# A two-stage attention and mixture-of-experts kernel: down weights read as they are, subtractions taken off POOL, seven blocks read gate and up weights at a register address of PE

## The chip, the cores and the metric

The kernel runs on the 8 cores of one Trainium2 chip, one batch element of 512 tokens by 512 features on each; the cores do not exchange data. The time is device microseconds of the slowest core. A profiled execution records one run; its page is that of the slowest core (core 5).

The engines are called PE (matrix products; PEld is its weight loads), DVE (vector), ACT (scalar functions and copies), POOL (vector work and the indirect DMAs) and SP (plain DMAs).

## The reference, cut to what matters

```python
x = x + tanh(g_xattn) * xattn(layernorm(x), ctx)            # cross attention, 16 heads
h = layernorm(x)
h = h + attention(rmsnorm(h, w_ln1), Wq, Wkva, Wkvb, Wo)     # causal, 16 heads
xn = rmsnorm(h, w_ln2)
shared = (silu(xn @ sWg) * (xn @ sWu)) @ sWd
probs = softmax(xn @ Wgate + expert_bias)                    # 8 experts
p, idx = top_k(probs, 2); p = p / sum(p)
routed = sum_k p[k] * (silu(xn @ Wg[idx[k]]) * (xn @ Wu[idx[k]])) @ Wd[idx[k]]
x = x + tanh(g_ffn) * (h + shared + routed)
```

Gate and up weights are 512 by 256, down weights 256 by 512, all in float32.

## The kernel before, in words

The program is written engine by engine, in straight order: each engine has one list of instructions, and semaphores tie the lists together. Nothing is scheduled by a planner; what stands first in an engine's list runs first.

**Split products.** Nearly every product is made from two rounded parts of each operand: a main part (a copy rounded to fp32r, by ACT) and a rest (the operand less its main part, by DVE or POOL). `split_sum` (L53) and `gate_up` (L1702) sum three products, `TERMS`, for each chunk of the contracted dimension. Only the attention weights' products with the values and with ones (L1437, L1450), the transposes and the small routing products take float32 operands whole.

**Stages.** Cross attention runs to about 130 us of the span, causal attention to about 262 us, and the output projection and the norms to about 276 us. Then comes the shared expert (`wide` for gate and up, `down(t)` for the four tiles of 128 tokens), and beside it the routing: `logits`, four small transposes, a long chain of small DVE instructions (`pick_of`), `ranks` (L1668, L1671, L1673: eleven small float32 products on PE), more small DVE instructions with `hidden_of` between them, and `rows_and_shares` (L1681). The result is `row_at`, which gives each block its rows.

**Blocks.** Routed tokens are packed into 15 blocks (`SLOTS`) of 128 rows: one first block for each of the 8 experts, in the order `ORDER`, and seven extra ones that take what overflows an expert, so the expert of an extra block is known only at run time (`over_from`, read into registers by each engine that needs it, L585, L866, L1286). One block goes so: POOL gathers its rows by an indirect DMA from DRAM (L549); PE turns them (L1690); ACT and DVE split them (L822, L1252); PE multiplies by gate and up weights, 12 products (L1702, in two parts); ACT takes the silu (L829), DVE the product with up (L1259); PE turns that (L1715); ACT and DVE split it (L836, L1263); PE multiplies by the down weights, 6 products (L53); DVE scales by the share (L1272); POOL adds the rows to `out` in DRAM by an indirect DMA (L559). Each scatter waits until the one before has landed, and each gather until the rows two blocks before are turned. The weights of a block are split beside it: gate and up by ACT (L806) and DVE (L1247), down by ACT (L815) and POOL (L541). PE's list is software-pipelined over the blocks: in step i it does the first half of `gate_up(i)`, `turn_hidden(i-1)`, `turn_rows(i+1)`, the second half of `gate_up(i)` and `s_down(i-1)`. POOL's list in step i is `scatter(i-2)`, `gather(i+2)`, `rest_of_down(i)`.

**Other names that the prediction uses.** L1137 is the residual sum over four tiles of `x_tok` on DVE, which stands ahead of the routing chain. L1141 is the rest of the shared expert's down weights. L572 scales `y_norm` on POOL, L575 takes the rest of the first block's gate and up weights there, L566 the rest of the shared expert's hidden values. L854 is the shared silu on ACT. Three of the expert weights' loads (`load_raw` 5, 6, 7) are issued by SP at about 311 us, when the places they overwrite are free; the four stores of `x_tok` to `out` are ACT's, and POOL's first scatter waits for them.

## Time and profile before

| what | us |
|---|---|
| median of three runs (450.4 to 451.26) | 450.96 |
| the profiled execution | 451.08 |
| its span on the slowest core, first to last instruction | 449.3 |
| spans of the eight cores | 446.3 to 449.3 |
| PE busy | 375.6 (84%) |
| DVE busy | 261.5 (58%) |
| POOL busy | 202.9 (45%) |
| ACT busy | 180.7 (40%) |

The profiled execution lies within the three runs' range, and its time is 1.8 us more than its span. A busy share is a mean over stages with different limits, so it says little here: in the attentions PE is nearly always busy, in the blocks it is not. The page also gives the clock granted to PE in each of 40 slices, and the chain of work that ended last, which names for each moment the work that the end of the program depended on.

### The profile page before, as it was taken

Reading aid. Unit: us, or ns where it says so; the run is one execution under the profiler, and the core shown is the slowest. Engines: PE = TensorE matmul, PEld = TensorE weight load, DVE = VectorE, ACT = ScalarE, POOL = GpSimd, SP = SyncE. Lnnn points to the kernel's source line nnn. Section 1 sums busy time; section 2 is a strip of 40 time slices with the busy share of each in tenths; the row PEclk is TensorE's granted clock in tenths of the full one; section 3 lists DMA queues with packets and bytes.
Section 4 is the critical chain, followed back from the end, with each engine's and each line's share of the span. In section 5 each row is a group of like instructions: output and inputs, shape, how many; then the busy total and the mean of one; then the engine's idle time right before and its main releaser. Section 6 shows DMA issues by size and latency. Waiting matters only on the chain.

```text
span 449.3 us, 7153 instructions; the slowest of 8 cores (446.3 to 449.3 us)
## 1 busy us (share of the span) xinstructions
PE 375.6 (84%) x2876; PEld 254.8 (57%) x2876; DVE 261.5 (58%) x445; ACT 180.7 (40%) x266; POOL 202.9 (45%) x192
## 2 busy tenths in 40 slices
PE   3889999999997989999999899696586697596760
PEld 2666653434465867755555476595464575465640
DVE  2565656877268356434554757943383857884830
ACT  2444245655732141233453525212082564463510
POOL 1259700163742333443464328514228566567661
PEclk9899999999998999999999989968897978986896
DMA  8952110020000000064000059302965334334243
GB/s 203 297 181 71 20 75 1 2 74 23 1 0 1 1 1 1 0 205 173 1 2 3 1 145 351 156 29 76 292 240 82 61 49 79 60 53 87 48 49 45
DMA packets 8768, 36.39 MB, mean 81 GB/s; under 512 B 1312, under 2 KB 1312, under 8 KB 6816
## 3 DMA queue, kind: packets, MB, share of 16 engines
q1 hardware_dynamic: 3744, 25.18, 17.5%
q0 software_dynamic: 3600, 8.14, 10.7%
q10 hardware_dynamic: 1392, 2.62, 1.5%
q8 instruction: 23, 0.38, 0.4%
q14 instruction: 9, 0.07, 0.1%
HBM read 29.39 MB, written 6.55 MB: 80 GB/s over the span
## 4 chain that ended last, share of the span: by engine, by line
PE 55%; DVE 13%; DMA 10%; issue 7%; POOL 6%; ACT 5%; ACTq 1%; DVEq 1%; POOLq 0%; SPq 0%
PE banks L53 15%; PE banks L1355 10%; PE banks L1363 7%; DMA v<-rows_of_y,row_at 6%; PE banks L1450 5%; PE banks L1437 5%; PE banks L1459 4%; PE banks L1702 3%; DMA out<-sums,row_at 3%; DVE arena L1247 3%; DVE x_tok L1137 2%; DMA stage<-in_ctx 2%; POOL out L559 2%; ACT arena L806 1%; PE banks L1690 1%
## 5 line engine op out<-in xcount | busy, mean ns | idle before, releaser
L943 DVE TENSOR_REDUCE neg_max<-banks 128x1 f32<-128x512 f32 (+3 forms) x128 | 69.0, 585 | 41.9 <-PE banks L1367 27.0
L686 ACT ACTIVATE prob<-banks 128x1024 f32<-128x1024 f32 (+3 forms) x64 | 54.3, 862 | 66.2 <-PE banks L1355 65.9
L1363 PE MATMUL banks<-qk 32*128 32x512 f32 (+2 forms) x384 | 60.4, 395 | 0.2
L1702 PE MATMUL banks<-arena 128*128 128x512 f32 x180 | 55.0, 447 | 3.4 <-DVE arena L1252 3.4
L1355 PE MATMUL banks<-qk 32*128 32x512 f32 (+2 forms) x384 | 50.4, 392 | 4.5 <-ACT prob L686 1.8
L1247 DVE TENSOR_TENSOR arena<-raws,arena 128x1024 fp32r<-128x1024 f32 x28 | 47.8, 1748 | 6.7 <-ACT arena L806 6.7
L1355 PEld LDWEIGHTS banks<-qk 32*128 32x128 f32 x384 | 27.7, 183 | 38.2 <-issue 20.1
L1702 PEld LDWEIGHTS banks<-arena 128*128 128x128 f32 x180 | 37.1, 214 | 11.9 <-DVE arena L1252 4.3
L53 PE MATMUL banks<-xT,arena 128*128 128x512 f32 (+1 forms) x180 | 41.1, 382 | 1.8 <-ACT v L616 1.1
L541 POOL TENSOR_TENSOR arena<-raws,arena 128x1024 fp32r<-128x1024 f32 x15 | 37.5, 2499 | 10.0 <-ACT arena L815 8.6
L559 POOL DMA_INDIRECT out<-sums,row_at x15 | 23.9, 1590 | 37.3 <-DVE sums L1272 30.1
L1363 PEld LDWEIGHTS banks<-qk 32*128 32x128 f32 x384 | 33.5, 183 | 5.9 <-DVE neg_max L943 3.6
L53 PEld LDWEIGHTS banks<-xT,arena 128*128 128x128 f32 x180 | 31.4, 188 | 9.2 <-ACT v L616 1.9
L471 POOL TENSOR_SCALAR_AFFINE_SELECT prob<-prob 128x256 f32<-128x256 f32 x32 | 13.4, 423 | 43.3 <-ACT prob L686 43.1
L53 PE MATMUL banks<-arena,turned_parts 128*128 128x512 f32 x90 | 29.0, 468 | 3.5 <-issue 2.3
L1690 PE MATMUL banks<-ident,v 128*128 128x128 f32 x60 | 11.2, 317 | 24.7 <-DMA v<-rows_of_y,row_at 24.7
L806 ACT ACTIVATE arena<-raws 128x1024 fp32r<-128x1024 f32 (+2 forms) x29 | 29.9, 1084 | 0.0
L1437 PE MATMUL banks<-prob,v 128*32 128x512 f32 (+3 forms) x256 | 29.4, 531 | 0.0
L1450 PE MATMUL banks<-prob,ones 128*32 128x512 f32 (+3 forms) x256 | 29.3, 534 | 0.0
L1459 PE MATMUL banks<-arena,oT 128*128 128x512 f32 x96 | 24.8, 412 | 2.9 <-DVE oT L988 2.9
L53 PEld LDWEIGHTS banks<-arena,turned_parts 128*128 128x128 f32 x90 | 21.2, 239 | 10.0 <-issue 2.5
L822 ACT ACTIVATE arena<-banks 128x512 fp32r<-128x512 f32 x15 | 9.0, 598 | 43.6 <-PE banks L1690 34.6
(219 smaller groups left out, 690.3 us busy)
## 6 DMA issues: line engine op xcount, KB each, us to landing
raws<-in_experts SPq DMA_DIRECT2D x8, 1536.0 KB, 16.1
stage<-in_Wq SPq DMA_DIRECT2D x2, 1024.0 KB, 5.6
stage<-in_ctx SPq DMA_DIRECT2D x2, 512.0 KB, 6.6
...
```

What stands on the lines that cost most here:

```text
L53: last = pe.matmul(out, stationary(a, k), moving(b, k), start=(n == 0), stop=(n == 3 * len(chunks) - 1))
L541: nc.gpsimd.tensor_tensor(w[:, 1, GU:WE], raw[:, GU:WE], w[:, 0, GU:WE].bitcast(F32), ALU.subtract).then_inc(s_d_rest, 1)
L686: nc.scalar.activation(prob[:, k % 2, 2 * p:2 * p + 2, q0:], banks[:, 2 * p:2 * p + 2, at:at + T - q0], ACT.Exp, scale=(D2 if causal else ...
L806: nc.scalar.activation(w[:, 0, at], raw[:, at], ACT.Copy).then_inc(s_gu_main, 1)
L943: nc.vector.tensor_reduce(neg_max_of[:, h:h + 1, t], bank[at][:, 0:(t + 1) * P if causal else T], AX_X, ALU.max, negate=True).then_inc(s.m ...
L1247: nc.vector.tensor_tensor(w[:, 1, at], raw[:, at], w[:, 0, at].bitcast(F32), ALU.subtract).then_inc(s_gu_rest, 1)
L1355: return pe.matmul(to, *terms[n], start=(n == 0), stop=(n == len(terms) - 1))
L1363: return pe.matmul(to[:, 0:width], *terms[n], start=(n == 0), stop=(n == len(terms) - 1 and not causal), skip_group_check=causal)
L1437: last = pe.matmul(bank[PV_BANK][head(h), first:], v[:, k, c:c + HD], prob[:, place % 2, h, first:], start=(place == 0), stop=(place == TT ...
L1450: last = pe.matmul(bank[SUM_BANK][head(h), first:], ones[:], prob[:, place % 2, h, first:], start=(place == 0), stop=(place == TT - 1), sk ...
L1459: product = pe.matmul(bank[out_bank[t]], oT[:, a_, g, t * P:(t + 1) * P], w[:, b_, g, :], start=(g == 0 and n == 0), stop=(g == G - 1 and ...
L1702: last = pe.matmul(bank[i % 2], pT[i % 2][:, a_, k], w_[:, b_, 2 * k * I:2 * (k + 1) * I], start=(k == 0 and n == 0), stop=(k == KC - 1 an ...
```

## The change

The stored weights are the same, and so is what is computed. The parts:

- **Down products whole.** `down` and `s_down` multiply float32 by float32, two products for each output tile in place of six; `hidden_main`, `hidden_rest`, `d_main_of`, `rest_of_down`, `s_d_main_of` and `rest_of_hidden` are gone from ACT, POOL and DVE.
- **Extra blocks whole.** For the seven extra blocks `gate_up` multiplies float32 rows (`pT_whole`) by the raw weights, four products in place of twelve, and PE itself forms the address from a register. The register loads of ACT, DVE and POOL are gone; PE has them now, between `turn_rows(0)` and the first `gate_up`. No engine splits weights or rows for these blocks.
- **The first block's gate and up rests** move from POOL (one instruction) to DVE (two halves, placed around the reading of the routing result).
- **The residual sums** on DVE (L1137) move from ahead of the routing to behind it, in front of the sums with the shared expert.
- **Ranks in bfloat16**, counts of zeros and ones: five products in place of eleven.
- **POOL's list**: `gather(i+2)` ahead of `scatter(i-2)`, and no arithmetic in the block loop.
- **Loads**: an expert's weights are loaded in pieces of at most 2048 elements of a row; `load_raw(5)` waits for the shared expert's down products.

```diff
+    spare_b = sb("spare_b", [P, 1280], BF16)
...
-    sT = [turned_parts[:, 512 * n:512 * (n + 1)].rearrange("p (a j c) -> p a j c", a=2, j=IC)
-          for n in range(2)]
+    sT = [v_flat[:, 1024 + I * n:1024 + I * (n + 1)].rearrange("p (j c) -> p j c", j=IC) for n in range(2)]
+    pT_whole = [spare[:, n * C:(n + 1) * C].rearrange("p (k c) -> p k c", k=KC) for n in range(2)]
...
-            sp.dma_start(raw_of(e), w_experts[e + 1]).then_inc(raws_in[e], 16)
+            sp.dma_start(raw_of(e), w_experts[e + 1], max_dma_last_dim=2048).then_inc(raws_in[e], 16)
...
-        sp.wait_ge(hid_rest, 2)
+        sp.wait_ge(down_sum, TT)
...
-        pool.wait_ge(s_gu_main, SEEN + 1)
-        w = expert_w[1]
-        nc.gpsimd.tensor_tensor(w[:, 1, 0:GU], raw_of(ORDER[0])[:, 0:GU], w[:, 0, 0:GU].bitcast(F32),
-                                ALU.subtract).then_inc(s_gu_first, 1)
-        hidden_rest(0)
         pool.wait_ge(y_stored, 16)
         pool.wait_ge(zeros_out, 32)
         pool.wait_ge(rows_ready, SEEN + 1)
         gather(0)
-        hidden_rest(1)
         gather(1)
-        pool.wait_ge(over_ready, SEEN + 1)
-        starts = [nc.gpsimd.value_load(over_from[0:1, n:n + 1], min_val=0, max_val=(E - 1) * WE) for n in range(E - 1)]
         for i in range(SLOTS):
             if i == 2:
                 pool.wait_ge(stored, TT * 16)
+            if i + 2 < SLOTS:
+                gather(i + 2)
             if i >= 2:
                 scatter(i - 2)
-            if i + 2 < SLOTS:
-                if i:
-                    gather(i + 2)
-            if i < E:
-                rest_of_down(i, raw_of(ORDER[i]))
-            else:
-                rest_of_down(i, raws[:, bass.ds(starts[i - E], WE)])
-            if i == 0:
-                gather(2)
...
-        def s_d_main_of(i, raw):
-
-            w = expert_w[(i + 1) % 2]
-            if i == 1:
-                act.wait_ge(down_sum, TT)
-            elif i:
-                act.wait_ge(s_down_sum, SEEN + i - 1)
-            nc.scalar.activation(w[:, 0, GU:WE], raw[:, GU:WE], ACT.Copy).then_inc(s_d_main, 1)
-
         def s_main_of(i):
 
             act.wait_ge(s_turned, SEEN + i + 1)
             if i >= 2:
                 act.wait_ge(s_gu_sum, SEEN + i - 1)
-            nc.scalar.activation(pT[i % 2][:, 0], tiles_of(2 + i % 2), ACT.Copy).then_inc(s_main, 1)
+            to = pT[i % 2][:, 0] if i < E else pT_whole[i % 2]
+            nc.scalar.activation(to, tiles_of(2 + i % 2), ACT.Copy).then_inc(s_main, 1)
...
-        act.wait_ge(over_ready, SEEN + 1)
-        starts = [nc.scalar.value_load(over_from[0:1, n:n + 1], min_val=0, max_val=(E - 1) * WE) for n in range(E - 1)]
-        raw_for = lambda i: raw_of(ORDER[i]) if i < E else raws[:, bass.ds(starts[i - E], WE)]
         for i in range(SLOTS + 1):
             if i:
                 s_silu_of(i - 1)
-            if i and i + 1 < SLOTS:
-                s_gu_mains(i + 1, raw_for(i + 1))
+            if i and i + 1 < E:
+                s_gu_mains(i + 1, raw_of(ORDER[i + 1]))
             if i:
                 sh_main_of(i - 1)
             if i + 1 < SLOTS:
                 s_main_of(i + 1)
-            if 0 < i < SLOTS:
-                s_d_main_of(i, raw_for(i))
...
-        for t in range(TT):
-            nc.vector.scalar_tensor_tensor(out=x_tok[:, t], in0=y[:, t], scalar=tgf[:, 1:2], in1=x_tok[:, t],
-                                           op0=ALU.mult, op1=ALU.add).then_inc(base_ready, 1)
-
-        dve.wait_ge(d_main, 1)
-        nc.vector.tensor_tensor(expert_w[0][:, 1, GU:WE], d_raw, expert_w[0][:, 0, GU:WE].bitcast(F32),
-                                ALU.subtract).then_inc(d_rest, 1)
...
+        rest_of_gu(0, raw_of(ORDER[0]), (0,))
...
+        def shared_sum(t):
+
             dve.wait_ge(down_sum, t + 1)
+            dve.wait_ge(base_ready, TT)
             nc.vector.scalar_tensor_tensor(out=x_tok[:, t], in0=banks[:, 4 + t, :], scalar=tgf[:, 1:2],
                                            in1=x_tok[:, t], op0=ALU.mult, op1=ALU.add).then_inc(added, 1)
+
+        for t in range(TT):
+            nc.vector.scalar_tensor_tensor(out=x_tok[:, t], in0=y[:, t], scalar=tgf[:, 1:2], in1=x_tok[:, t],
+                                           op0=ALU.mult, op1=ALU.add).then_inc(base_ready, 1)
+        shared_sum(0)
+        shared_sum(1)
...
-            if i and i + 1 < SLOTS:
-                rest_of_gu(i + 1, raw_for(i + 1))
+            if i and i + 1 < E:
+                rest_of_gu(i + 1, raw_of(ORDER[i + 1]), (0,))
             if i >= 2:
                 take_rows(i - 2)
-            if i:
-                rest_of_hidden(i - 1)
-            if i + 1 < SLOTS:
+            if i and i + 1 < E:
+                rest_of_gu(i + 1, raw_of(ORDER[i + 1]), (1,))
+            if i + 1 < E:
                 rest_of_rows(i + 1)
         take_rows(SLOTS - 1)
...
-            split_sum(pe, banks[:, 4 + t, :], lambda a_, j: hT[:, a_, j, t * P:(t + 1) * P],
-                      lambda a_, j: w[:, a_, GU + j * C:GU + (j + 1) * C], range(IC)).then_inc(down_sum, 1)
+            for j in range(IC):
+                last = pe.matmul(bank[4 + t], hidden[:, j, t * P:(t + 1) * P], d_raw[:, j * C:(j + 1) * C],
+                                 start=(j == 0), stop=(j == IC - 1))
+            last.then_inc(down_sum, 1)
...
-            one = ones_row[:].bitcast(F32)
-            flat_both = spare[:, 1376:1408]
-            pe.matmul(bank[0][:, 0:TT * E], before_it, flat_both, start=True, stop=False)
-            for t in range(TT - 1):
-                for later in range(t + 1, TT):
-                    pe.matmul(bank[0][:, later * E:(later + 1) * E], one, both[:, t], start=False, stop=(later == TT - 1 and t == TT - 2))
+            pe.matmul(bank[0][:, 0:(TT + 1) * E], strict, both_b, start=True, stop=True)
             for t in range(TT):
-                last = pe.matmul(bank[0][:, TT * E:TT * E + E], one, both[:, t], start=(t == 0), stop=(t == TT - 1))
+                later = TT - t
+                last = pe.matmul(bank[0][:, (t + 1) * E:(TT + 1) * E].rearrange("p (t e) -> p t e", t=later), one_b,
+                                 both[:, t:t + 1].broadcast_to([P, later, E]), start=False, stop=True,
+                                 skip_group_check=True)
...
-            if i:
-                pe.wait_ge(s_gu_rest, SEEN + 2 * i - 1 + part)
-            else:
-                pe.wait_ge(s_gu_first, 1)
+            if i >= E:
+                for k in range(2 * part, 2 * part + 2):
+                    last = pe.matmul(bank[i % 2], pT_whole[i % 2][:, k],
+                                     raws[:, bass.ds(starts[i - E], WE)][:, 2 * k * I:2 * (k + 1) * I],
+                                     start=(k == 0), stop=(k == KC - 1))
+                if part:
+                    last.then_inc(s_gu_sum, 1)
+                return
...
-            pe.wait_ge(sh_rest, SEEN + i + 1)
-            pe.wait_ge(s_d_rest, SEEN + i + 1)
+            raw = raw_of(ORDER[i]) if i < E else raws[:, bass.ds(starts[i - E], WE)]
+            pe.wait_ge(sh_main, SEEN + i + 1)
             if i >= 2:
                 pe.wait_ge(s_taken, SEEN + i - 1)
-            w_ = expert_w[(i + 1) % 2]
-            split_sum(pe, bank[6 + i % 2], lambda a_, j: sT[i % 2][:, a_, j],
-                      lambda b_, j: w_[:, b_, GU + j * C:GU + (j + 1) * C], range(IC)).then_inc(s_down_sum, 1)
+            for j in range(IC):
+                last = pe.matmul(bank[6 + i % 2], sT[i % 2][:, j], raw[:, GU + j * C:GU + (j + 1) * C],
+                                 start=(j == 0), stop=(j == IC - 1))
+            last.then_inc(s_down_sum, 1)
...
-        pe.wait_ge(hid_rest, 1)
-        pe.wait_ge(d_rest, 1)
+        pe.wait_ge(hidden_done, 1)
+        pe.wait_ge(d_in, 16)
         pe.wait_ge(logit_read, 1)
         down(0)
         down(1)
         rows_and_shares()
-        pe.wait_ge(hid_rest, 2)
+        pe.wait_ge(hidden_done, 2)
         down(2)
         down(3)
         turn_rows(0)
+        pe.wait_ge(over_ready, SEEN + 1)
+        starts = [pe.value_load(over_from[0:1, n:n + 1], min_val=0, max_val=(E - 1) * WE) for n in range(E - 1)]
         for i in range(SLOTS + 1):
             if i < SLOTS:
-                pe.wait_ge(s_rest, SEEN + i + 1)
+                if i < E:
+                    pe.wait_ge(s_rest, SEEN + i + 1)
+                else:
+                    pe.wait_ge(s_main, SEEN + i + 1)
```

**DVE, where the causal attention's output has been normalised and the routing begins.** In the rows before, the first is the split of the turned rows, then the residual sums, the rest of the shared down weights, and the first routing instruction (logits plus bias into `sums`):

```order
L1059 TENSOR_TENSOR oT<-banks,oT 128x4x128 x4
L1137 SCALAR_TENSOR_TENSOR x_tok<-stage,tgf,x_tok 128x512 x4
L1141 TENSOR_TENSOR arena<-sums,arena 128x1024
L1165 TENSOR_TENSOR sums<-banks,ebias 128x32
L62 MEMSET waited 128x1
```

The same place of the changed kernel:

```order
L1000 TENSOR_TENSOR oT<-banks,oT 128x4x128 x4
L1107 TENSOR_TENSOR sums<-banks,ebias 128x32
L62 MEMSET waited 128x1
L1111 MAX sums<-sums 128x8 x4
L62 MEMSET waited 128x1
```

The five large instructions between the split and the first routing instruction are gone from here; the four residual sums stand later, behind `over_from`.

**POOL, from the scaling of `y_norm` into the block loop.** Before (`L541` is the subtraction for the down weights):

```order
L572 TENSOR_TENSOR prob<-prob,w_of 128x512 x4
L575 TENSOR_TENSOR arena<-raws,arena 128x2048
L566 TENSOR_TENSOR arena<-prob,arena 128x2x256
L549 DMA v<-rows_of_y,row_at 128x512
L566 TENSOR_TENSOR arena<-prob,arena 128x2x256
L549 DMA v<-rows_of_y,row_at 128x512
```

and in the loop, twice round:

```order
L559 DMA out<-sums,row_at 640x512
L549 DMA v<-rows_of_y,row_at 128x512
L541 TENSOR_TENSOR arena<-raws,arena 128x1024
L559 DMA out<-sums,row_at 640x512
L549 DMA v<-rows_of_y,row_at 128x512
L541 TENSOR_TENSOR arena<-raws,arena 128x1024
```

Of the changed kernel, the same stretch, with two rounds of the loop:

```order
L557 TENSOR_TENSOR prob<-prob,w_of 128x512 x4
L541 DMA v<-rows_of_y,row_at 128x512 x5
L551 DMA out<-sums,row_at 640x512
L541 DMA v<-rows_of_y,row_at 128x512
L551 DMA out<-sums,row_at 640x512
L541 DMA v<-rows_of_y,row_at 128x512
```

The subtractions and register loads are gone, and five gathers now stand ahead of the first scatter, where there were four.

**PE, one step of the loop over the extra blocks.** Before (the same for every block):

```order
L1702 MATMUL banks<-arena 128x512 x6
L53 MATMUL banks<-arena,turned_parts 128x512 x6
L1702 MATMUL banks<-arena 128x512 x6
L1715 MATMUL banks<-ident,o_norm 128x128 x2
L1690 MATMUL banks<-ident,v 128x128 x4
```

and in the changed kernel, the step of the first extra block, where each ISA row forms an address from a register (`L1661` is the down product of the block before, still at a fixed address):

```order
L1630 ISA
L1630 MATMUL banks<-raws,spare 128x512
L1630 ISA
L1630 MATMUL banks<-raws,spare 128x512
L1651 MATMUL banks<-ident,o_norm 128x128 x2
L1623 MATMUL banks<-ident,v 128x128 x4
L1630 ISA
L1630 MATMUL banks<-raws,spare 128x512
L1630 ISA
L1630 MATMUL banks<-raws,spare 128x512
L1661 MATMUL banks<-raws,v 128x512 x2
```

Eighteen products of 512 columns for a block have become six, each with whole float32 operands.

## Rows read from the trace of the kernel before

**Rows 1.** Waits, 315 to 450 us (total us, times, longest).

```profile
PE banks L1690 <- DMA v<-rows_of_y,row_at: 24.7, 9, 4.3
```

**Rows 2.** Chain that ended last (start, us, what), 255-316 us.

```profile
277.87 9.41 DVE x_tok L1137 x4
...
291.33 0.64 PE banks L1668 x2
...
296.20 9.32 PE banks L53 x48
305.52 1.72 PE banks L1681 x16
```

**Rows 3.** Timeline (start, us, engine, line, tile, [idle before]), 278-316 us.

```profile
283.86 3.13 PE L53 MATMUL banks<-oT,arena 128*128 128x256 f32 x24
...
288.34 0.18 DVE L1165 TENSOR_TENSOR sums<-banks,ebias 128x32 f32<-128x32 f32 x1
...
299.05 0.69 DVE L1161 TENSOR_TENSOR prob<-banks,prob 128x512 f32<-128x512 f32 x1 [1.03 <-PE banks L53]
...
308.52 1.11 POOL L549 DMA_INDIRECT v<-rows_of_y,row_at  x1 [6.75 <-DVE share L1234]
...
315.43 0.60 PE L1690 MATMUL banks<-ident,v 128*128 128x128 f32 x4
```

**Rows 4.** From the timeline of PE in the block loop.

```profile
344.70 2.91 PE L1702 MATMUL banks<-arena 128*128 128x512 f32 x6
...
350.82 0.38 PE L1715 MATMUL banks<-ident,o_norm 128*128 128x128 f32 x2
...
351.40 1.63 PE L1702 MATMUL banks<-arena 128*128 128x512 f32 x6
352.86 1.54 PE L53 MATMUL banks<-arena,turned_parts 128*128 128x512 f32 x6
...
359.78 1.12 PE L1690 MATMUL banks<-ident,v 128*128 128x128 f32 x4 [3.79 <-DMA v<-rows_of_y,row_at]
```

**Rows 5.** Timeline of PE, first attention: full float32 products.

```profile
117.15 1.07 PE L1437 MATMUL banks<-prob,v 128*32 128x512 f32 x8
118.04 1.04 PE L1450 MATMUL banks<-prob,ones 128*32 128x512 f32 x8
```

**Rows 6.** Timeline of POOL: the first scatter and the last two.

```profile
336.87 1.64 POOL L559 DMA_INDIRECT out<-sums,row_at  x1 [3.73 <-DVE sums L1272]
...
435.82 1.56 POOL L559 DMA_INDIRECT out<-sums,row_at  x1 [1.34 <-DMA out<-sums,row_at]
441.30 1.56 POOL L559 DMA_INDIRECT out<-sums,row_at  x1 [3.92 <-DMA out<-sums,row_at]
```

**Rows 7.** DMA issue to landing: L559 (scatter), then L549 (gather).

```profile
DMA to landing us min/median/max: 4.5/4.9/5.1
...
DMA to landing us min/median/max: 4.3/5.0/11.2
```

**Rows 8.** Chain: ACT's register loads, then a read at a register address.

```profile
321.38 0.49 ACTq L866
...
325.38 0.61 ACT arena L822
...
378.38 0.05 ACT o_norm L829
...
378.66 1.06 ACT arena L806
```

**Rows 9.** POOL gather behind a DVE subtraction, then all fifteen gathers.

```profile
403.05 1.90 POOL L549 DMA_INDIRECT v<-rows_of_y,row_at  x1 [0.27 <-issue]
...
L549 POOL DMA_INDIRECT v<-rows_of_y,row_at x15: 944/983/1897, 308.5 to 418.3; - x15
```

**Rows 10.** Windows (stretch, length, busy by engine, PEclk, DMA, GB/s).

```profile
296.00:303.00 7.00, 7.00 (x39) 6.96 (x40) 5.32 (x21) 1.58 (x2) 1.30 (x1) 0.64 0.01 2
```

**Rows 11.** Page, part 2: granted clock in 40 slices.

```profile
PEclk9899999999998999999999989968897978986896
```

91 lines of the change are left out of this document (28 added, 63 removed).

## The prediction

> **What bounds the kernel now.** I read three views in this order: the chain of waits that ended last, the timeline around the routing, and the timeline of PE and POOL in the block loop. The attentions, up to 276 us, are untouched by the change, so the search is in the last 173 us.
>
> First stretch, 278 to 316 us. The chain runs through four residual sums on DVE that take 9.41 us together, though they are four small sums [rows 2]; POOL works in SBUF all that time. Only then does the first routing instruction start, at 288.34 [rows 3]. PE has finished the products that it can do without the routing at 283.86 + 3.13 = 286.99 [rows 3] and stands until 291.33 [rows 2]. Then come eleven tiny float32 products, until 296.20, and 48 products at a low clock until 305.52 [rows 2]: the granted clock of 296 to 303 us is 0.64 [rows 10], a mix of the two levels, 1.2 and 2.4 GHz, behind that standstill.
>
> Second stretch, the blocks. PE's turn of a block starts at 343.94 and 359.78 in the pattern [rows 4]: two blocks in 16 us, 8 us each. The reason is a gather: PE waits for it 24.7 us in nine waits, up to 4.3 us each [rows 1]. POOL issues a gather only behind a scatter, and that scatter waits for DVE's last step of its block. After each wait PE is slow as well: six products take 2.91 us instead of 1.46 [rows 4]. So the loop is bound by a round trip through POOL, not by the arithmetic of any engine.
>
> **The change, part by part.** All times are of the profiled execution (span 449.3, total 451.08, which stands 0.1 us above the median of 450.96).
>
> *Residual sums moved, one rest dropped.* The routing waits for the logit transposes instead, which end as the row of 283.86 starts [rows 3]. It can then start at 284.0, 4.3 us earlier. The products of the ranks wait for the silu behind the same chain, so they move from 291.33 to 287.0, just when PE is free. PE no longer stands, so I take the high clock for what follows.
>
> *Ranks.* Eleven products took 296.20 - 291.33 = 4.87 us [rows 2], 0.44 each at a low clock. Five take between 0.5 (a quarter of that each, one pass at the high clock) and 2.2 (the same each); I take 0.9 with the result's way out, since they are single-pass and at the high clock. The counts are out at 287.9.
>
> *Routing on DVE.* From 296.2 to the end of the second `hidden_of`'s wait at about 304.2 it is 8.0 us, of which 1.03 is a wait for PE [rows 3], which will be early. So 7.0 us, ready at 294.9. PE does 36 products of 256 columns by about 292.6, then two `down` tiles.
>
> *What a whole float32 product costs.* The trace has none of 128 by 128 with 512 columns. Nearest are the products with 32 output columns: four heads take 118.04 - 117.15 = 0.89 us, in eight records, so two for each product [rows 5]. If the four strips run side by side, one full product costs 0.89; if only two do, 0.45. No less, since six split products take 1.46, 0.24 each for one pass [rows 4]. I take 0.89: two records that each cost twice a pass.
>
> The Trainium skill ("FP8 and Floating Point Precision", TensorE Precision Notes) says that true float32 takes four passes through the array. By that the product would cost 4 x 0.24 = 0.96; this case's row gives 0.89, so rule and row stand close, and an estimate by the rule adds 6 x 0.07 = 0.4 us to each extra block, 3 us in all.
>
> *Down whole.* A tile's six products (1.46) become two (1.78): 0.3 more, on PE's path. `down(0)` and `down(1)` end at 292.6 + 3.6 = 296.2, the rows' products (1.72 [rows 2]) at 297.9, and DVE gives `row_at` at 298.4. The first gather goes at 299.2 instead of 308.52 [rows 3]. `down(2)` and `down(3)` no longer wait for POOL and end at 301.5. The gather lands 5.0 us behind its issue [rows 7], at 304.2, so `turn_rows(0)` starts there and not at 315.43 [rows 3]: 11.2 us gained.
>
> *Register loads on PE.* ACT's seven took from 321.38 to 325.38, 4.0 us [rows 8]. On PE they start with the turn, at 304.6, and end at 308.6; the split of the rows hides 1.5 us of it. The first products follow at the low clock for a while: 2.9 us at worst, 1.5 at best; I take the middle. The gather of block 1 was issued at 300.5, that of block 2 at about 305; with the raw weights being loaded gathers took up to 11.2 us [rows 7], so they land by 310.6 and 316.2. `turn_rows(2)` at 316.2, then half of a `gate_up` (1.46), a down (1.78), DVE's step and POOL's start (1.3): the first scatter goes at about 321.2 instead of 336.87 [rows 6], 15.7 us gained. DVE has the four residual sums more in this stretch, 4 x 0.69 by a DVE step of the same size [rows 3], and POOL's former subtraction for block 0. It is through at about 310, beside PE's loads and the gathers. Without that cover, these some 4 us would be on the path.
>
> *The loop.* PE's step for a split block: turns 351.40 - 350.82 = 0.58, two halves of 1.46 [rows 4], down 1.78, together 5.28. For an extra block: 0.58 + 4 x 0.89 + 1.78 = 5.92. PE has thus slightly more to do than before; what goes is the wait. A gather now goes as soon as the rows two blocks before are turned, so it has about two steps, 10.5 us, for its 5.0. ACT and DVE lose work in every step (no down weights, no hidden rest) and keep only the small steps in extra blocks; what they did fitted beside PE's 5 us of products before, with POOL holding DVE up, so I cost it at nothing. Were DVE the longer one in split blocks, each microsecond of it would cost seven. POOL has the two issues, 1.6 [rows 6] and 1.0 [rows 9].
>
> What is late next is the chain of scatters, each behind the landing of the last: 441.30 - 435.82 = 5.48 [rows 6], with 4.5 to 5.1 of landing [rows 7], whether a gather is queued behind or not. Fourteen of these from 321.2 end at 398. PE's pace gives the last but one at 321.2 + 6 x 5.28 + 7 x 5.92 = 394.3, and the last one 5.5 behind, 399.8. The two nearly meet; the later one counts.
>
> *DVE against POOL's issues.* A gather issued just behind a DVE subtraction took 1.90 us instead of the median 0.98 [rows 9]. In the changed order DVE's second subtraction stands right behind the step that releases the scatter, in five blocks. I add 2.0 us (five times 0.9 would be 4.5; most of it meets a scatter that is waiting anyway). The last scatter starts at 401.8.
>
> The Trainium skill ("SBUF — State Buffer", the "DVE blocks DMA" trap) says that GpSimd cannot write descriptors while VectorE holds the port they share. The row of 1.90 us agrees; were it to hit every one of the five scatters in full, the rule would make it 4.5 us instead of my 2.0.
>
> *Sum.* Before, the last scatter went at 441.30 and the span ended at 449.3, 8.0 later. Now 401.8 + 8.0 = 409.8; with the 1.8 between span and total, **411.6 us**, 39.4 less than 451.0. Of these, 15.7 come ahead of the first scatter and 23.8 in the loop. The pieces of the loads and the bfloat16 constants on POOL I cost at nothing: they lie beside transfers and attention work; below nothing too, as shorter pieces may let a gather through sooner.
>
> **The rivals.**
>
> *A, the register addresses show.* Each of 42 products is formed behind a register instruction. ACT loses 0.23 us from the end of one step (378.43) to the next (378.66) at such a place [rows 8], where elsewhere its steps overlap. If PE loses 0.2 each, that is 8.4 us, 420.0. Against it: a float32 product is long, and the next one's address can be formed beneath it.
>
> *B, denser transfers stretch.* Scatter and gather come at 5.5 to 6 us instead of 8. If a landing grows from 4.9 to 6.2, the pitch is 6.9: 321.2 + 14 x 6.9 + 8.0 + 1.8 = 427.6. Against it: landings of 4.9 to 5.1 already include ones with a gather close behind.
>
> *C, float32 at 0.45.* PE's steps fall to 4.4 and 3.3, the scatters alone set the pace: 398 + 8.0 + 1.8, less 1 us at the start, 406.8. For it: only that the row allows it.
>
> *D, the start gains less.* Gathers of 11.2 us and the low clock eat 6 us of the 15.7: 418.
>
> *E, slower.* PE stays at the lower level through the block loop: each step doubles, 73 us more, 486. It decides from 39.4 / 73 = 54% of the loop on. The granted clock falls here behind each wait (0.64 [rows 10]) and is 0.9 or more in the dense attentions [rows 11], which have float32 products in them. The denser loop looks like those, so I give it little.
>
> **How the numbers follow.** Forecast (405 to 418) 0.58; A 0.12; B 0.13; C 0.08; D 0.05; E 0.04. 404 to 424 holds the forecast, A, C and D, 0.83, and a start of B. What a measurement of this kernel can tell from no change is about 0.2%, 0.9 us. Faster: all but E and a remainder, 0.95; within 0.2%: 0.01; slower 0.04.
>
> **What would show each step.** Right: DVE's first routing instruction near 284 and no PE standstill before the ranks; the first gather near 299 and `turn_rows(0)` near 304; the first scatter near 321; PE idle in the loop under 1 us a block; whole products at 0.89 apart; scatters 5.5 to 6 apart; the last near 402. Wrong: PE waiting for gathers or for DVE's scaled rows in the loop (B), gaps of 0.2 us between whole products (A), a clock below 0.8 there (E), the start of the loop behind 325 (D).

## The result, and the profile after

| | before | changed kernel |
|---|---|---|
| median | 451.11 us | 414.96 us |
| the profiled execution | 451.08 us | 415.0 us |
| its span | 449.3 us | 413.3 us |
| PE busy | 375.6 (84%) | 363.6 (88%) |
| DVE busy | 261.5 (58%) | 215.4 (52%) |
| POOL busy | 202.9 (45%) | 160.2 (39%) |
| ACT busy | 180.7 (40%) | 152.0 (37%) |
| first and last scatter | 336.87, 441.30 | 324.11, 405.12 |

The kernel became faster: ratio 0.92, 95% interval 0.9179 to 0.9221. (In one execution of each kernel, at 480.6 and at 428.53 us, some cores ran slower at a lower granted clock: the ratio leaves both out, the medians of the table do not, and without them they are 450.96 and 414.92.) The time lies 3.4 us above the forecast of 411.6 and inside the range. The bottom row is the one to remember: the scatters begin 12.8 us earlier and take 81.0 us instead of 104.4, and behind the last one both kernels need 8 us more.

The timeline of the changed kernel from 285 to 319 us; the columns are those of [rows 3]:

```profile
285.77 3.13 PE L53 MATMUL banks<-oT,arena 128*128 128x256 f32 x24
285.88 0.19 DVE L1107 TENSOR_TENSOR sums<-banks,ebias 128x32 f32<-128x32 f32 x1 [6.10 <-PE banks L1674]
...
288.93 0.24 PE L1604 MATMUL banks<-spare_b 128*128 128x32 bf16 x4
...
289.03 4.55 PE L53 MATMUL banks<-oT,arena 128*128 128x256 f32 x36
...
300.02 1.32 POOL L541 DMA_INDIRECT v<-rows_of_y,row_at  x1 [17.28 <-DVE share L1177]
...
302.27 4.19 SPq L312 DMA_DIRECT2D raws<-in_experts  x3
...
304.47 0.66 PE L1623 MATMUL banks<-ident,v 128*128 128x128 f32 x4 [2.23 <-DMA v<-rows_of_y,row_at]
...
309.43 2.90 PE L1640 MATMUL banks<-arena 128*128 128x512 f32 x6 [4.31 <-DVE arena L1103]
313.39 1.11 PE L1623 MATMUL banks<-ident,v 128*128 128x128 f32 x4 [1.06 <-DMA v<-rows_of_y,row_at]
```

PE goes from the routing's products (L1601, L1604) straight into its next 36, where it had stood [rows 2, 3]. The first gather starts 8.5 us earlier than the one of 308.52 [rows 3]. The last two rows are less good. PE reaches the first `gate_up` only at 309.43; the row names a subtraction that had ended, and what lies between is the seven register loads (shown below by moving them). The turn of block 1 then waits for a gather until 313.39.

What that does to the clock; columns: stretch, its length, busy time and instructions of each engine, granted clock, share of the DMA engines, GB/s:

```profile
303.00:306.00 3.00, 0.66 (x4) 0.42 (x4) 2.19 (x4) 0.60 (x1) 0.69 (x2) 1.00 0.33 81
306.00:310.00 4.00, 0.57 (x2) 0.50 (x2) 4.00 (x5) 0.00 (x0) 0.35 (x1) 0.60 1.02 258
310.00:314.00 4.00, 2.94 (x9) 1.93 (x8) 0.07 (x1) 0.00 (x0) 0.00 (x0) 0.50 0.99 266
314.00:318.00 4.00, 4.00 (x14) 3.25 (x13) 1.12 (x2) 1.49 (x3) 0.95 (x1) 0.62 1.02 381
318.00:390.00 72.00, 71.52 (x262) 42.30 (x261) 32.95 (x44) 28.39 (x51) 30.92 (x23) 1.00 0.58 119
...
326.00:330.00 4.00, 4.00 (x20) 2.84 (x19) 3.33 (x4) 2.90 (x5) 1.48 (x2) 1.00 0.97 239
330.00:334.00 4.00, 4.00 (x16) 2.60 (x15) 2.98 (x5) 2.37 (x4) 2.60 (x2) 1.00 0.27 34
```

PE was busy 1.23 of 7 us between 303 and 310, and from 306 to 318 the clock is 0.50 to 0.62, at or near the 1.2 GHz level. Then it is 1.00, the 2.4 GHz level, and PE is busy 71.5 of 72 us. The three last raw weight loads lie here too: the DMA engines are full from 306 until about 330 (share 0.97 to 1.02), and at 0.27 in the 4 us behind that. So of the scatters only the first, at 324.11, runs beside them.

PE in the loop of the changed kernel, a step with split products and one with whole ones:

```profile
328.64 0.38 PE L1651 MATMUL banks<-ident,o_norm 128*128 128x128 f32 x2
...
333.79 0.38 PE L1651 MATMUL banks<-ident,o_norm 128*128 128x128 f32 x2
...
361.66 0.38 PE L1651 MATMUL banks<-ident,o_norm 128*128 128x128 f32 x2
...
364.04 1.88 PE L1661 MATMUL banks<-raws,v 128*128 x4
365.75 1.88 PE L1630 MATMUL banks<-raws,spare 128*128 x4
367.47 0.38 PE L1651 MATMUL banks<-ident,o_norm 128*128 128x128 f32 x2
```

A split block takes 333.79 - 328.64 = 5.15 us, an extra block 367.47 - 361.66 = 5.81. Two whole products (four records) take 365.75 - 364.04 = 1.71, so 0.86 each. Turns of 0.66 and six products of 0.86 make 5.8, the whole step: there is no gap left for the register addresses. PE is through with its last `down` at 397.3.

POOL's issues of scatters, with the idle time ahead of each and what ended it:

```profile
324.11 2.36 POOL L551 DMA_INDIRECT out<-sums,row_at  x1 [2.46 <-DVE sums L1202]
...
331.10 1.59 POOL L551 DMA_INDIRECT out<-sums,row_at  x1 [3.31 <-DMA out<-sums,row_at]
...
338.05 2.04 POOL L551 DMA_INDIRECT out<-sums,row_at  x1 [3.71 <-DMA out<-sums,row_at]
...
344.05 1.58 POOL L551 DMA_INDIRECT out<-sums,row_at  x1 [2.67 <-DMA out<-sums,row_at]
...
399.76 1.55 POOL L551 DMA_INDIRECT out<-sums,row_at  x1 [3.64 <-DMA out<-sums,row_at]
405.12 1.55 POOL L551 DMA_INDIRECT out<-sums,row_at  x1 [3.81 <-DMA out<-sums,row_at]
```

and the longest waits of PE, POOL's scatters and DVE behind 305 us (engine and line, waited for; us in total, times, longest):

```profile
POOL out L551 <- DMA out<-sums,row_at: 41.2, 13, 4.2
...
DVE sums L1202 <- DMA out<-sums,row_at: 8.0, 4, 3.8
...
PE banks L1623 <- DMA v<-rows_of_y,row_at: 1.3, 2, 1.1
```

PE's 24.7 us of waiting for gathers [rows 1] have become 1.3. Of the 14 waits between scatters 13 are for the landing of the scatter before. The last two rows are 5.4 us apart, but the first four intervals are 7.0, 7.0, 6.0 and 6.0: (405.12 - 324.11) / 14 = 5.79 us in the mean.

### The profile page after: what moved, and what is told of

Same layout as the page of the kernel before. It is cut to its first block, busy times and chain, and to the rows that moved or that the text cites. A ratio compares the mean times of both kernels' runs of the same rounds, so it can differ in the third digit from the quotient of the medians.

```text
span 413.3 us, 6852 instructions; the slowest of 8 cores (408.9 to 413.3 us)
## 1 busy us (share of the span) xinstructions
PE 363.6 (88%) x2793; PEld 225.2 (54%) x2793; DVE 215.4 (52%) x410; ACT 152.0 (37%) x235; POOL 160.2 (39%) x176
## 3 DMA queue, kind: packets, MB, share of 16 engines
q0 software_dynamic: 3600, 8.14, 11.2%
## 4 chain that ended last, share of the span: by engine, by line
PE 55%; DMA 23%; DVE 6%; issue 5%; POOL 5%; ACT 3%; SPq 0%; POOLq 0%; DVEq 0%; ACTq 0%
DMA out<-sums,row_at 17%; PE banks L53 15%; PE banks L1288 11%; PE banks L1296 8%; PE banks L1383 6%; PE banks L1370 5%; PE banks L1392 4%; DMA prob<-in_W_k 3%; DMA v<-rows_of_y,row_at 3%; PE banks L1640 1%; PE banks L1300 1%; POOL arena L359 1%; ACT prob L656 1%; POOL prob L468 1%; DVE neg_max L884 1%
## 5 line engine op out<-in xcount | busy, mean ns | idle before, releaser
L1640 PE MATMUL banks<-arena 128*128 128x512 f32 x96 | 30.4, 458 | 4.3 <-DVE arena L1103 4.3
L541 POOL DMA_INDIRECT v<-rows_of_y,row_at x15 | 16.2, 1078 | 36.1 <-DVE share L1177 17.3
L1661 PE MATMUL banks<-raws,v 128*128 128x512 f32 (+1 forms) x60 | 28.3, 594 | 0.6 <-ACT v L791 0.6
L1630 PE MATMUL banks<-raws,spare 128*128 x56 | 26.3, 593 | 0.0
L1392 PE MATMUL banks<-arena,oT 128*128 128x512 f32 x96 | 23.6, 398 | 2.9 <-DVE oT L929 2.9
L909 DVE RECIPROCAL o_norm<-sums 128x128 f32<-128x128 f32 (+1 forms) x18 | 21.8, 1210 | 7.4 <-ACT sums L685 7.4
L1640 PEld LDWEIGHTS banks<-arena 128*128 128x128 f32 x96 | 19.2, 208 | 10.8 <-issue 7.1
L387 POOL TENSOR_TENSOR o_norm<-sums,o_norm 128x512 f32<-128x512 f32 x6 | 7.9, 1310 | 41.2 <-DVE o_norm L909 41.2
L1194 DVE TENSOR_TENSOR o_norm<-banks,o_norm 128x256 f32<-128x256 f32 x15 | 6.4, 424 | 32.1 <-ACT o_norm L784 32.1
L1392 PEld LDWEIGHTS banks<-arena,oT 128*128 128x128 f32 x96 | 17.6, 188 | 9.9 <-DVE oT L929 3.7
```

What stands on the lines that cost most here:

```text
L1392: product = pe.matmul(bank[out_bank[t]], oT[:, a_, g, t * P:(t + 1) * P], w[:, b_, g, :], start=(g == 0 and n == 0), stop=(g == G - 1 and ...
L1630: last = pe.matmul(bank[i % 2], pT_whole[i % 2][:, k], raws[:, bass.ds(starts[i - E], WE)][:, 2 * k * I:2 * (k + 1) * I], start=(k == 0), ...
L1640: last = pe.matmul(bank[i % 2], pT[i % 2][:, a_, k], w_[:, b_, 2 * k * I:2 * (k + 1) * I], start=(k == 0 and n == 0), stop=(k == KC - 1 an ...
L1661: last = pe.matmul(bank[6 + i % 2], sT[i % 2][:, j], raw[:, GU + j * C:GU + (j + 1) * C], start=(j == 0), stop=(j == IC - 1))
```

## The experiments

Times are medians, each ratio stands against runs of the kernel before on the same chip, in brackets its 95% interval. "Changed kernel" is the one of this document.

### What bounds the changed kernel

**a_two_chains**: the blocks' scatters go alternately to two buffers, each waiting only for the one before it in its own buffer. The second buffer is not added to the output, so odd blocks' contributions are missing from it.

```diff
-            if i:
-                pool.wait_ge(scattered, 16 * i)
-            nc.gpsimd.indirect_dma_start(out, ...
+            if i >= 2:
+                pool.wait_ge(chains[i % 2], 16 * (i // 2))
+            nc.gpsimd.indirect_dma_start((out, out_odd)[i % 2], ...
```

> The changed kernel, but the odd blocks' rows are scattered into a second DRAM buffer and never added to the result (that part of the sum is left out), so a scatter waits only for the one two blocks before. Theory 1 (from the first scatter on, the chain of scatters, each behind the landing of the last, sets the end): the chain goes slack, PE's last down product near 397 us sets the last scatter at about 398.5, the span ends near 407 and the time is about 408.5, 6 to 7 us less than 415. Theory 2 (PE's products, 88% busy, set the end): no change, 415. POOL's waits for landings fall from 41 us to under 10 by theory 1.

Measured 406.73 us, 0.9005 [0.8972, 0.9038]: 8 us less than the changed kernel, somewhat more than theory 1's 6 to 7. Its waits behind 300 us:

```profile
POOL out L551 <- DVE sums L1203: 19.8, 7, 4.5
...
POOL out_odd L551 <- DVE sums L1203: 17.1, 6, 4.2
```

No scatter waits for a landing any more; 13 of 15 wait for the results, that is for PE's pace of 5.8 us, and the other two find them ready. The serial chain of scatters is what bounds the loop of the changed kernel. PE is next, 6 us behind in the trace (last scatter at 399.29 instead of 405.12).

**a_split_extra**: the extra blocks' gate and up weights are split again, read by ACT and DVE at a register address; PE does six split products for each half.

```diff
-            if i and i + 1 < E:
+            if i and i + 1 < SLOTS:
                 rest_of_gu(i + 1, src, (0,))
...
-            to = pT[i % 2][:, 0] if i < E else pT_whole[i % 2]
+            to = pT[i % 2][:, 0]
```

> The changed kernel, with the seven extra blocks' gate and up products split again in twelve (mains on ACT, rests on DVE, each loading its register in the step before), down products whole. Theory 1 (scatter chain): PE's step falls from 5.8 to about 5.2 us, yet the scatters stay 5.5 to 5.7 apart: 415 to 419, the more for DVE subtractions that hold up POOL's issues. Theory 2 (PE bound): 7 x 0.5 = 3.5 us less, 411.5.

Measured 417.28 us, 0.9245 [0.9209, 0.928]: 2.3 us more, though PE's step gets shorter (5.2 us). The interval just touches that of the changed kernel, so the trace has to carry the reading. The scatters take 407.87 - 323.33 = 84.5 us instead of 81.0. The difference lies in the extra blocks: five scatters there are 6.1 to 6.8 us apart instead of 5.4 to 5.7, and the issues reach 2.64 us instead of 1.58:

```profile
366.26 1.21 DVE L1108 TENSOR_TENSOR arena<-raws,arena 128x1024 fp32r<-128x1024 f32 x1
...
366.29 2.64 POOL L551 DMA_INDIRECT out<-sums,row_at  x1 [3.77 <-DMA out<-sums,row_at]
```

The issue starts just behind a DVE subtraction and is longer by 1.06 us, nearly the length of that subtraction. So the raw gate and up weights bring 2 to 3 us (2.0 by the ratios), not by PE but for the most part by the subtractions that DVE no longer makes beside POOL's issues.

**a_order**: POOL issues the scatter of a step ahead of its gather, as the kernel before does.

```diff
+            if i >= 2:
+                scatter(i - 2)
             if i + 2 < SLOTS:
                 gather(i + 2)
-            if i >= 2:
-                scatter(i - 2)
```

> The changed kernel with POOL's two issues in the old order, the scatter of block i-2 ahead of the gather of block i+2. If the round trip scatter, gather (5 us), turn, half a gate_up, down, scaling closes over two blocks it takes 1.9 + 5.0 + 3.6 to 3.9 + 1.1 = 11.6 to 12.0 us, 5.8 to 6.0 a block: 2 to 4 us more, 417 to 419, with PE waits for gathers of about 1 us in every other step. Rival (the order was the main cause of the 8 us a block of before): 435 to 445.

Measured 417.36 us, 0.924 [0.9206, 0.9274], 2.4 us more, again with an interval that touches the changed kernel's. The waits behind 300 us are again split between the results and the landings:

```profile
POOL out L551 <- DVE sums L1202: 38.0, 10, 8.0
...
POOL out L551 <- DMA out<-sums,row_at: 16.4, 5, 4.2
```

The scatters take 409.17 - 324.64 = 84.5 us here. The round trip through POOL is back, and PE waits for gathers again (9.2 us in six waits), but without subtractions on POOL the trip takes only 6.0 us a block, where a scatter chain takes 5.5 to 5.8 anyway.

### Which part brought the loop's gain

**b_gather_first**: the kernel before, with the gather ahead of the scatter; nothing else.

```diff
             if i + 2 < SLOTS:
                 if i:
                     gather(i + 2)
+            if i >= 2:
+                scatter(i - 2)
```

> The kernel before with one change: in POOL's loop the gather of block i+2 stands ahead of the scatter of block i-2 (subtractions stay on POOL). Theory 1: the gather leaves the round trip, the loop is then set by scatters and by DVE and POOL holding each other up, about 6.3 us a block instead of 8: 20 us less, about 430. Rival (POOL's subtractions and DVE's share of them were what stretched the loop): under 5 us less, 446 to 451.

Measured 446.22 us, 0.9874 [0.9828, 0.992]: 5 to 6 us of the 36. The theory's 430 missed by far; the rival's 446 to 451 holds, if at its lower edge. PE now waits for the rests of the hidden rows, which DVE makes (L1263):

```profile
348.13 2.12 PE L53 MATMUL banks<-arena,turned_parts 128*128 128x512 f32 x6 [2.17 <-DVE turned_parts L1263]
```

There are twelve such waits, 18.6 us, where there had been nine for gathers, 24.7 us [rows 1]. One wait had covered the other.

**b_down_whole**: the kernel before, with all down products whole and float32 (PE reads an extra block's weights at a register address, loaded one in each step), so that POOL has no subtractions; order of scatter and gather as before.

```diff
-            split_sum(pe, bank[6 + i % 2], lambda a_, j: sT[i % 2][:, a_, j], ...
+            for j in range(IC):
+                last = pe.matmul(bank[6 + i % 2], sT[i % 2][:, j], raw[:, GU + j * C:GU + (j + 1) * C], ...
```

> The kernel before with one part of the change: the down products (shared, first and extra blocks) take float32 operands whole, so POOL has no subtraction in the loop and at the hidden values; PE loads a register for the down address in each of seven steps. POOL's order (scatter first), the sums ahead of the routing, POOL's first gate and up rest, the float32 ranks and the split extra blocks stay. Theory 1 (POOL's subtractions held up DVE and POOL's own issues, and with them the scatter): the loop runs at 6.0 us a block as in a_order, the first scatter comes some 8 us earlier: 421 to 428. Rival (the gather behind the scatter is the bound by itself): 440 or more.

Measured 436.4 us, 0.9696 [0.9672, 0.972]: between the two expectations, so both sizes missed. Its waits behind 300 us:

```profile
POOL out L550 <- DVE sums L1214: 40.7, 10, 6.7
...
PE banks L1632 <- DMA v<-rows_of_y,row_at: 19.4, 12, 4.7
```

PE waits for twelve gathers: the round trip still bounds the loop, with 425.71 - 333.56 = 92.2 us from the first scatter to the last. The first scatter comes 3.3 us earlier, not the 8 that were expected; it waits for the stores of `x_tok`.

**b_down_gather**: the same, with POOL's order of b_gather_first as well.

```diff
             if i + 2 < SLOTS:
                 gather(i + 2)
+            if i >= 2:
+                scatter(i - 2)
```

> The kernel before with two parts of the change: down products whole (as in b_down_whole, 436.4) and the gather ahead of the scatter (alone 4.8 us less in b_gather_first, where PE then waited for DVE's hidden rests, held up by POOL's subtractions). Theory (the two need each other: only without subtractions on POOL is the gather's place worth a microsecond or more a block): 422 to 428. Rival (the two just add): 436.4 - 4.8 = 431.6, 430 to 433.

Measured 429.04 us, 0.9538 [0.95, 0.9576], between the two expectations. "They need each other" is not shown: the two single effects add up to 0.9696 - 0.0126 = 0.957, inside the interval. What its trace shows is worth more. POOL, from the gather ahead of the first scatter on:

```profile
334.49 1.89 POOL L540 DMA_INDIRECT v<-rows_of_y,row_at  x1 [13.47 <-DMA out<-x_tok]
336.65 1.64 POOL L550 DMA_INDIRECT out<-sums,row_at  x1 [0.27 <-issue]
...
342.08 1.59 POOL L550 DMA_INDIRECT out<-sums,row_at  x1 [1.64 <-DVE sums L1211]
...
395.14 2.29 POOL L550 DMA_INDIRECT out<-sums,row_at  x1 [2.71 <-DMA out<-sums,row_at]
...
417.62 1.55 POOL L550 DMA_INDIRECT out<-sums,row_at  x1 [3.92 <-DMA out<-sums,row_at]
```

From the first to the last it is 81.0 us, as in the changed kernel, so these two edits alone take the loop from 104.4 to 81.0. That the two kernels agree is the sum of two opposite things, though. Here the raw weights have landed before the first scatter, and the first five scatters follow at 5.4 to 5.6 us; later, with DVE splitting for the extra blocks, five are 6.0 to 6.5 apart and their issues take 2.3 to 2.6 us. In the changed kernel the extra blocks' scatters are 5.2 to 5.8 apart, but the first four intervals are 7.0, 7.0, 6.0 and 6.0. Some 4 us won and some 4 lost. What the rest of the change brings in sum is the earlier start: 336.65 to 324.11, 12.5 us, of 12.3 in the spans (425.6 to 413.3); the medians are 14.1 apart, as this trace is of the fastest execution of its kernel.

### What brought the earlier start

**b_sums_late**: the kernel before, with the four residual sums moved behind the routing.

```diff
             turned_rest(oT, Y_BANK, y_main, y_rest, t)
-        for t in range(TT):
-            nc.vector.scalar_tensor_tensor(out=x_tok[:, t], ...
```

> The kernel before with only the four residual sums moved from ahead of the routing to behind it. By the prediction's step the routing starts 4.3 us earlier and the ranks with it; behind the routing 2.8 us of DVE come back beside other work, and the down products still wait for POOL's hidden rest: 3 to 4 us less than before, 447 to 448. Rival (POOL's wait for the write of the rows, or its hidden rest, sets the blocks' start anyway): within 1 us of before.

Measured 446.28 us, 0.989 [0.9856, 0.9924], 5.0 us less by the ratio, somewhat more than the 3 to 4 expected. The routing starts at 285.34, three us earlier than in [rows 3], and in this execution PE's four transposes of the logits come 1.4 us later (284.89 against 283.52), so 4.4 us are gained. By itself the move does what the prediction says. POOL's subtraction L575 then falls on the routing, where one small instruction takes 1.75 us; the same one takes 0.16 in the kernel before:

```profile
285.98 1.75 DVE L1168 TENSOR_TENSOR pick<-sums 128x4 f32<-128x4 f32 x1
```

**a_sums_early**: the changed kernel, with the sums back ahead of the routing.

```diff
             turned_rest(oT, Y_BANK, y_main, y_rest, t)
+        for t in range(TT):
+            nc.vector.scalar_tensor_tensor(out=x_tok[:, t], in0=y[:, t], scalar=tgf[:, 1:2], in1=x_tok[:, t],
```

> The changed kernel with the four residual sums back ahead of the routing. With POOL's big subtraction gone from there, DVE has 6.1 us of idle time before the routing, and the sums need 2.8 us and some waiting for POOL's four scalings. Theory: they fit, 414 to 415.5, so it was the POOL subtraction and not the sums' place that held the routing up. Rival (the prediction's step, the place of the sums is worth 4.3 us): 418 to 419.

Measured 413.63 us, 0.9185 [0.9164, 0.9205]: no loss. The sums in its trace, and below them POOL's subtraction in the kernel before:

```profile
280.57 5.02 DVE L1078 SCALAR_TENSOR_TENSOR x_tok<-stage,tgf,x_tok 128x512 f32<-128x512 f32 x4
287.65 0.19 DVE L1110 TENSOR_TENSOR sums<-banks,ebias 128x32 f32<-128x32 f32 x1 [2.06 <-PE banks L1674]
```

```profile
281.69 5.04 POOL L575 TENSOR_TENSOR arena<-raws,arena 128x2048 fp32r<-128x2048 f32 x1
```

The sums take 5.02 us where they had taken 9.41 [rows 2], and DVE then still waits 2.06 us for PE. In the kernel before, POOL's rests of the first block's gate and up weights (L575) lay beside the sums, from 281.69 to 286.73, and the change moves that work as well. DVE's rest of the shared down weights (L1141, 1.21 us), which is gone too, would still fit into the 2.06. So two edits had taken away the same wait, the move of the sums and the move of L575, and either is enough. That L575 stretches the sums is read from these traces; no run takes it away alone.

**a_ranks32**: the changed kernel, with the ranks in eleven float32 products.

```diff
-            pe.matmul(bank[0][:, 0:(TT + 1) * E], strict, both_b, start=True, stop=True)
+            pe.matmul(bank[0][:, 0:TT * E], before_it, flat_both, start=True, stop=False)
+            for t in range(TT - 1):
+                for later in range(t + 1, TT):
+                    pe.matmul(bank[0][:, later * E:(later + 1) * E], one, both[:, t], start=False, ...
...
```

> The changed kernel with the ranks again as eleven float32 products. In before they took 4.87 us behind a standstill, at a granted clock of about 0.65. Theory: with PE running up to them they take 22 records of 0.11, 2.4 us instead of 0.4, and the end moves by those 2 us: 416.5 to 417.5. By the prediction's step (4.0 us from this edit alone): 419. Rival (the chain of scatters absorbs it): 415.

Measured 416.66 us, 0.9264 [0.9239, 0.9288]; by the ratios 2.9 us more than the changed kernel (0.0064 x 451), by the medians 1.7.

```profile
290.19 0.41 PE L1603 MATMUL banks<-spare 128*128 128x32 f32 x2
290.43 1.48 PE L1606 MATMUL banks<-spare,ones_row 128*128 128x8 f32 x12
291.77 1.04 PE L1608 MATMUL banks<-spare,ones_row 128*128 128x8 f32 x8
292.67 4.57 PE L53 MATMUL banks<-oT,arena 128*128 128x256 f32 x36
```

From 290.19 to 292.67 they take 2.5 us, in 22 records. The granted clock is 1.00 here. The 4.87 us of the prediction were the same 22 records behind a standstill, at a granted clock of 0.50: about half of what the ranks had cost was the clock.

**a_late_loads**: the changed kernel; PE's seven register loads come one in each step from the third on, instead of all behind the first turn.

```diff
-        starts = [pe.value_load(over_from[0:1, n:n + 1], ...) for n in range(E - 1)]
+        starts = []
         for i in range(SLOTS + 1):
+            if 2 <= i <= E:
+                n = i - 2
+                starts.append(pe.value_load(over_from[0:1, n:n + 1], ...))
```

> The changed kernel, with PE's seven register loads taken from ahead of the first block and put one by one into steps 2 to 8 of the loop. Theory 1: PE starts the first gate and up products at about 306.5 instead of 309.4, the chain of scatters starts up to 3 us earlier and ends as much earlier: 412 to 413; the loads, 0.6 us each, vanish in PE's slack behind the scatters. Rival: the gather of block 1, which takes 11 us while the raw weights are loaded, holds the start anyway: 414.5 to 415.

Measured 413.88 us, 0.9183 [0.9164, 0.9202], between the two expectations. PE and POOL in its trace:

```profile
307.14 0.75 PE L1623 MATMUL banks<-ident,v 128*128 128x128 f32 x4 [0.71 <-DMA v<-rows_of_y,row_at]
309.36 1.83 PE L1640 MATMUL banks<-arena 128*128 128x512 f32 x6 [1.46 <-issue]
```

```profile
324.03 1.10 POOL L541 DMA_INDIRECT v<-rows_of_y,row_at  x1 [10.67 <-DMA out<-x_tok]
325.40 1.64 POOL L551 DMA_INDIRECT out<-sums,row_at  x1 [0.27 <-issue]
...
334.75 1.59 POOL L551 DMA_INDIRECT out<-sums,row_at  x1 [6.22 <-DMA out<-sums,row_at]
```

`gate_up` follows the turn by 2.2 us instead of 5.0, so 2.8 us of the loads had been on PE's path. But POOL now waits 10.67 us for the stores of `x_tok`, which share the DMA engines with the raw weights; the scatter behind finds its results ready and starts at 325.40. In this execution the stage of the logits stands 3.0 us later (transposes at 288.46 against 285.43), so counted from there the first scatter is 1.7 us earlier than in the changed kernel. It then lands in 8.6 us instead of 6.2, and the second scatter, at 334.75, is 0.6 us later by the same count: the gain is spent on a landing beside the raw weights. Whether 0.7 us of the 2.8 remain by the ratios is not told by these runs, as the intervals overlap with the changed kernel's.

With the sums and L575 (4.3 us), the ranks (1.7 to 2.9) and the loads on PE, not all of the 12.5 us of the earlier start is told apart. That the loads now come in smaller pieces, and that POOL no longer has the hidden rests ahead of the gathers, was not tried by itself in the changed kernel.

### Can the start be had without the raw weights in the way?

**a_raw_spread**: the changed kernel, with the three last raw weight loads held back until the shared sums and the turns of blocks 1 to 3.

```diff
         sp.wait_ge(down_sum, TT)
+        sp.wait_ge(added, TT)
+        sp.wait_ge(s_turned, SEEN + 2)
         load_raw(5)
...
```

> The changed kernel, with the loads of raw weights 5, 6 and 7 held back until the shared sums are made and the rows of blocks 1, 2 and 3 are turned, so that they no longer run beside the first gathers and the stores of x_tok. Theory: the 11.7 us gather of block 1 lands in about 5 us, the stores in about 5 instead of 10, the first scatter goes 1 to 3 us earlier: 412 to 414. Rival (the loads then run beside the first scatters and stretch those instead): 415 or more.

Measured 419.61 us, 0.9317 [0.929, 0.9343]: worse by 5 us, as the rival said. How the loads then stretch a scatter is read in the next trace.

**a_improved**: the same, with the late register loads and the early sums, and with POOL's wait for the stores behind the gather.

```diff
+            if i + 2 < SLOTS:
+                gather(i + 2)
             if i == 2:
                 pool.wait_ge(stored, TT * 16)
-            if i + 2 < SLOTS:
-                gather(i + 2)
```

> The changed kernel with four small changes together: raw loads held back as in a_raw_spread, PE's register loads one by one in the loop, the residual sums ahead of the routing, and POOL's wait for the x_tok stores behind the gather of block 4. Theory 1 (the end is the first scatter plus 14 pitches of 5.5 to 5.6 plus 8.2): the first scatter goes at about 319.5, the end at 407 to 409. Rival (PE or the last landings do not follow): 412 or more.

Measured 416.16 us, 0.9245 [0.922, 0.927]; 407 to 409 missed. POOL in its trace:

```profile
321.30 1.81 POOL L555 DMA_INDIRECT out<-sums,row_at  x1 [4.17 <-DVE sums L1209]
...
332.48 2.65 POOL L555 DMA_INDIRECT out<-sums,row_at  x1 [8.10 <-DMA out<-sums,row_at]
```

The first scatter starts 2.8 us earlier than in the changed kernel (5.1 counted from the logits' transposes, which stand 2.3 later here), and its landing takes 10.4 us instead of the usual 4.8, with the DMA engines full of raw weights (share 0.97 and 1.04 from 318 to 330). What is a wait for a gather when the loads go early is a wait in the chain of scatters when they go late, and there each microsecond counts in full. The 4.6 MB have to pass somewhere; the earlier of the two places tried is the better one. No kernel that computes the whole output clearly beats the changed one: a_sums_early and a_late_loads stand 0.2 to 0.3% lower, with overlapping intervals.

## Why the prediction came out as it did

Point by point, with the time that each place has in the changed kernel's trace. This execution is of another core and its stage before the logits stands 1.9 us later (285.77 against the row of 283.86 [rows 3]).

- *Routing at 284.0*: 285.88, so 284.0 with the offset. The time was right; **the cause was one of two**: the 4.3 us were put down to the move of the residual sums. b_sums_late shows that the move alone brings them, a_sums_early that it is not needed once POOL's subtraction L575 is gone. The row had it: 9.41 us for four sums [rows 2], beside a DVE step of the same size at 0.69, and the prediction even named POOL as working in SBUF all that time. It read the stretch as given and only its place as what changes.
- *Ranks, 4.0 us gained*: PE does not stand, as said, and the five products take 0.3 us. But by a_ranks32 the edit is worth 1.7 to 2.9 us; the rest of the 4.0 is the clock (0.50 against 1.00) behind a standstill that another edit removes. Sum right, split wrong.
- *First gather 299.2, turn at 304.2, register loads until 308.6*: 300.02, 304.47, 309.43. Within 0.8, so by the turn the offset of 1.9 had been made up. a_late_loads shows that 2.8 us of the 5.0 between turn and `gate_up` were the loads.
- *Gather of block 1 by 310.6, first scatter at 321.2*: the gather landed 11.7 us behind its issue, at 313.4, beyond the 11.2 that [rows 7] had as the longest. That turn is 2.8 us late: **this is the first term that was mis-sized**. The forecast let the gather of block 2 set `turn_rows(2)`, at 316.2. It was PE instead: behind the late turn come twelve products that take 4.33 us at the low clock (0.62), and `turn_rows(2)` starts at 318.55, without a wait. From there to the first scatter, at 324.11, it is 5.6 us and not 5.0, with a DVE subtraction of 1.23 us ahead of the scaling. So the first scatter is 2.9 us late, which gives nearly all of the miss. The gain ahead of it is 12.8 us, not 15.7; rival D had the mechanism, and its price of 6 us was twice too high. On four of the other cores that gather is not on the chain, and their first scatters go at 318.9 to 320.5; the last ones of all eight lie between 400.7 and 405.1, and the slowest core is the one where the gather took longest.
- *PE's steps 5.28 and 5.92, the whole product 0.89*: 5.15, 5.81 and 0.86. The other value, 0.45 (rival C), is excluded. The Trainium skill ("FP8 and Floating Point Precision", TensorE Precision Notes) has four passes, by which an estimate was 0.96; the measured 0.86 is 3.6 times the 0.24 of one pass in [rows 4], so row and rule stand close and the row was the closer.
- *Rival A, register addresses*: 0.86 a product both where the address comes from a register and where it is fixed (four in `down(0)` and `down(1)` take 296.86 - 293.42 = 3.44). They do not show.
- *The pitch of the scatters*: **mis-sized too.** 5.5 holds for the last ten, (405.12 - 350.07) / 10. The first four intervals are 7.0, 7.0, 6.0 and 6.0: 4 us more. The first has a landing of 6.2 us beside the raw weight loads and an issue of 2.36, the third an issue of 2.04, the fourth a wait for DVE's scaled rows. The second has a landing of 6.2 us too, but the loads were over by then; on the other seven cores that landing takes 4.7 to 5.5, and what held this one stays open. That is rival B, but for the start and not for fourteen scatters. For it the prediction looked at gathers close behind a scatter, and not at the weight loads that its own earlier start brings beside the first one.
- *The loop before, "bound by a round trip through POOL"*: so it was, but not by that alone. With the trip gone and POOL's subtractions still there (b_gather_first) PE waits 18.6 us for DVE's hidden rests, and of the loop's 104.4 us only 9 go; with both gone 23.4.
- *"The two nearly meet"*: this was a wrong reading that cost nothing. The forecast let PE's pace set the end at 399.8 and the chain 398. a_two_chains shows that PE's work alone ends 6 us earlier than the chain. The 80.6 us that were forecast from first to last scatter (PE's pace and 2.0) stand against 81.0, but another term makes them.
- *2.0 us for DVE against POOL's issues*: two scatter issues of 15 are long, by 0.8 and 0.5 us, so 1.3. Both start while a DVE subtraction runs that had begun before them, at 323.74 and at 337.40, and that ends 0.85 and 0.58 us behind the issue's start. The issue of 331.10, in whose midst a subtraction begins, keeps its 1.59. So it counts which of the two comes first, and the 4.5 us of five such places did not come. The issues of 2.3 to 2.6 us in b_down_gather and a_split_extra lie behind subtractions in the same way. The Trainium skill ("SBUF — State Buffer", the "DVE blocks DMA" trap) tells of such a stall while DVE runs an operation in one of its 2-port modes; the traces show the long issues beside subtractions of two SBUF operands.
- *Last scatter 401.8, 8.0 and 1.8 behind it*: 405.12, 8.2 and 1.7. The sum: 2.9 (start) + 0.4 (loop) + 0.2 - 0.1 (end) = 3.4 us over.
- *Rival E, the low clock through the loop*: 1.00 from 318 to 390. Excluded. (411.6 and 73 make its price 485, not 486.)

The prediction also gave no shares to the loop's parts, and my first theory on them, that the order of gather and scatter is most of it, fell at once: alone it brings 1.3%. By ratios the way is 1, then 0.9696 with whole down products, 0.9538 with the gather first, 0.92 with the rest.
